# A bias that reaches the residual through an adding DMA instead of a matrix product

## The chip, the cores and the metric

The kernel runs on one core of a Trainium2 chip. The metric is the device time of one execution in microseconds (us). The core has a tensor engine (PE; PEld is its weight load), a vector engine (DVE), a scalar engine (ACT), GpSimd (POOL) and a sync engine (SP) that only issues transfers. Each engine takes its instructions in program order, and semaphores order the engines among each other. In a profile L551 is line 551 of the kernel's code.

## The reference

One transformer block over 16 sequences of 512 tokens with 512 features. The part that matters here is the second line:

```
x = L0_attn_x
x = x + attention(layernorm(x), Wqkv, bqkv, Wo, bo)      # 16 heads; ends in  out @ Wo + bo
x = x + experts(layernorm(x), router, ...)               # 32 experts, top 4; plus a shared FFN
```

So after the attention, each token's row is `x + out @ Wo + bo`: a product, a bias row that is the same for every token, and the residual x. The second layernorm reads that sum. The router then picks four experts of 32 for each token; an expert takes at most 320 rows.

## The kernel before

The kernel has two phases. The first goes over the sequences in a pipeline of 18 turns (`turns`). Turn i does three things side by side: the q, k, v projections of sequence i, the attention of sequence i-1, and the work that finishes sequence i-2: output product, second layernorm, router and shared FFN. Turns 2 to 15 hold all three kinds of work. Turn 16 has no projections any more. Turn 17 only finishes the last sequence. The second phase (`experts`) gathers the routed rows for each expert, runs the expert's products and adds the results into the output with indirect DMAs from POOL.

Every turn is cut into slots, and each engine walks the same slots and emits what a table puts there. The tables are lists of groups, `GROUPS` for the middle turns, `GROUPS_16` and `GROUPS_17` for the last two. An entry `("out", t, 4)` is the output product of the t-th 128 tokens in four slots. The second layernorm's scale, `scales2`, stands two slots behind the end of its out group on POOL. The row `x2n` that it yields stands four slots behind that end on ACT (`norm2`, L724).

For one block of 128 tokens the chain is this:

- SP loads the residual (L419) into `xres`. It first waits until the store of the sequence before (L423) has left that buffer.
- PE fills a PSUM bank: one matmul of `share` with `brow` (L551), which puts the bias there, and then the output product in four pieces. An fp32 product is made of three fp16 matmuls (L220 to L222), so 12 matmuls follow.
- DVE copies the bank out (L1036): `xres = bank * scale + xres`. It waits for the residual's load and for the last matmul. Then it takes the mean and variance of the row (L854, L855).
- POOL turns the variance into a scale (L1222, L1224, L1226), ACT writes `x2n`, and PE transposes `x2n` for the router and the FFN.

`brow` holds three fp16 parts of the bias, 32 rows each, and `share` is a constant, so the product of the two adds the bias to each of the 128 tokens with fp32's accuracy. DVE makes `brow` once, in slot 53 of turn 0 (`BV_ADDED`), by six operations (L1186 to L1191), after it has added a product of the value bias to `bo` (L1183). `bo` is a tile of 128 equal rows.

POOL's other work in this phase, in its stream around `scales2`, is the low halves of q and k (`qk_lo`, L1240), the triangular mask on the probabilities (`triangles`, L1247), and 16 small indirect DMAs per sequence that write the routing table (`scatter`, L1255). The experts' phase begins when the last 16 of these have landed and the table has been read back.

Of the kernel before, what the change touches and what calls it, by code (L numbers as in the profile page):

```python
# [15 lines left out]
P = 128  # L16
# [27 lines left out]
HS = 2.0 ** 4  # L44
BS = 2.0 ** 7

# [167 lines left out]
def both(pair, *index):  # L214
    return tuple(x[index] for x in pair)


def product(pe, out, w, x, start, stop):

    pe.matmul(out, w[0], x[0], start=start, stop=False)  # L220
    pe.matmul(out, w[0], x[1], start=False, stop=False)  # L221
    return pe.matmul(out, w[1], x[0], start=False, stop=stop)  # L222
# [8 lines left out]
def setup(nc, a, c, begin):  # L231

    with ExitStack() as ctx:
# [14 lines left out]
        def _(pool):  # L248
# [16 lines left out]
            pool.memset(c["half"][:, :], -0.5)  # L265
            pool.memset(c["share"][:, :], AS * WS / BS / HD)
            pool.memset(c["carry"][:, :], 0.0)
# [25 lines left out]
SPLIT_SLOT = {slot: place for place, slot in zip(range(3, 8), (8, 15, 22, 29, 92))}  # L293

BV_SPREAD, BV_PRODUCT, BV_ADDED = 38, 49, 53
ROW_SLOT = {slot: hg for hg, slot in enumerate((4, 12, 32, 35))}
# [18 lines left out]
def sequences(nc, a, c, ps, begin, ahead):  # L315
    with ExitStack() as ctx:
# [3 lines left out]
        xin_loaded = [sem(f"xin_loaded{t}") for t in range(TT)]  # L320
        xres_loaded = [sem(f"xres_loaded{t}") for t in range(TT)]
        out_stored = [sem(f"out_stored{t}") for t in range(TT)]

# [198 lines left out]
        def _(pe):  # L522
# [10 lines left out]
            def dense(i, slot, groups, before):  # L533
# [12 lines left out]
                if kind == "out":  # L546
                    if m == 0:
                        pe.wait_ge(aT_ready, s * HG + k + 1)
                    if k == 0:

                        pe.matmul(bank[:, :], c["share"][0:3 * HD, :], c["brow"][0:3 * HD, :], start=True, stop=False)  # L551
                    last = product(pe, bank[:, :], both(c["aT"], ALL, k, blk), both(c["wo"], ALL, k, ALL), False, k == DK - 1)
                elif kind == "xT":
# [283 lines left out]
        def _(dve):  # L837
# [188 lines left out]
            def copies(slot, groups):  # L1026
# [5 lines left out]
                if kind == "out":  # L1032
                    x1 = c["xres"][:, m, :]
                    dve.wait_ge(xres_loaded[m], (s + 1) * 16)
                    done_wait(dve, kind, m, s)
# [137 lines left out]
            def first_steps(slot):  # L1173
# [7 lines left out]
                if slot == BV_ADDED:  # L1181
                    dve.wait_ge(bv_done, 1)
                    link(dve.tensor_tensor(c["bo"][:, :], c["bo"][:, :], ps["o"][:, :], ALU.add))  # L1183

                    rest, brow = c["att"], c["brow"]
                    link(dve.tensor_scalar_mul(brow[:, :], c["bo"][:, :], BS))  # L1186
                    link(dve.scalar_tensor_tensor(rest[:, :], c["bo"][:, :], BS, brow[:, :], ALU.mult, ALU.subtract))
                    link(dve.tensor_copy(brow[HD:2 * HD, :], rest[HD:2 * HD, :]))
                    link(dve.tensor_copy(brow[2 * HD:3 * HD, :], rest[2 * HD:3 * HD, :]))
                    link(dve.tensor_tensor(rest[2 * HD:3 * HD, :], rest[2 * HD:3 * HD, :], brow[2 * HD:3 * HD, :], ALU.subtract))  # L1190
                    dve.tensor_copy(brow[2 * HD:3 * HD, :], rest[2 * HD:3 * HD, :]).then_inc(bo_ready, 1)  # L1191
                if slot in ROW_SLOT:
# [27 lines left out]
        def _(pool):  # L1220
# [30 lines left out]
            def scatter(s, n):  # L1251
                t, k = divmod(n, TOPK)
                if n == 0:
# [4 lines left out]
                    oob_is_err=False).then_inc(slots_scattered, 16)  # L1258

            def turn(i, par, proj, attn, fin, nxt):  # L1260
                plan = plan_of(i)
                for slot in range(plan.slots):
                    if attn and slot in TRI_SLOT:
                        triangles(i - 1, *TRI_SLOT[slot])
# [311 lines left out]
def transformer_block(nc, a):  # L1576
    with ExitStack() as ctx:
# [18 lines left out]
        with ExitStack() as first:  # L1596
# [33 lines left out]
            c["half"] = sb("half", [P, 1])  # L1630
            c["share"], c["brow"] = sb("share", [P, P], F16), sb("brow", [P, D], F16)
            c["stats1"], c["stats2"] = sb("stats1", [P, TT, 6]), sb("stats2", [P, TT, 6])
# [73 lines left out]
```

## Time and profile before

| what | us |
| --- | --- |
| time, median of 3 runs | 2333.48 (2331.37 to 2333.72) |
| span of the profiled execution | 2342.3 |
| PE busy | 2179.9 (93%) |
| ACT busy | 1599.2 (68%) |
| DVE busy | 1510.0 (64%) |
| POOL busy | 1037.9 (44%) |

The busy times are of the profiled execution, whose span is 8.8 us (0.4%) longer than the median of the runs. The profile gives no other time for that execution, so differences are worked out within its span and then set on the median. The page cuts the span into 40 slices of 58.6 us. PE is busy in nine tenths or more of each slice from the 4th to the 30th; slices 31 to 33 (about 1757 to 1932 us, where turns 16 and 17 run) have 8 tenths each, and slice 34 (1932 to 1991 us, where the experts begin) has 6. The whole span has 42262 instructions.

### The profile page before, as it was taken

Reading aid. Unit: us, or ns where it says so; the run is one execution under the profiler, and the core shown is the slowest. Engines: PE = TensorE matmul, PEld = TensorE weight load, DVE = VectorE, ACT = ScalarE, POOL = GpSimd, SP = SyncE. Lnnn points to the kernel's source line nnn. Section 1 sums busy time; section 2 is a strip of 40 time slices with the busy share of each in tenths; the row PEclk is TensorE's granted clock in tenths of the full one; section 3 lists DMA queues with packets and bytes.
Section 4 is the critical chain, followed back from the end, with each engine's and each line's share of the span. In section 5 each row is a group of like instructions: output and inputs, shape, how many; then the busy total and the mean of one; then the engine's idle time right before and its main releaser. Section 6 shows DMA issues by size and latency. Waiting matters only on the chain. (4 is left out here: it accounts for less than half of the span.)

```text
span 2342.3 us, 42262 instructions
## 1 busy us (share of the span) xinstructions
PE 2179.9 (93%) x14044; PEld 1141.8 (49%) x14044; DVE 1510.0 (64%) x5010; ACT 1599.2 (68%) x3889; POOL 1037.9 (44%) x1495
## 2 busy tenths in 40 slices
PE   7779999999999999999999999999998886999997
PEld 3334444444444444444444444444444334666664
DVE  5654657666666666757676666666667565766674
ACT  5457787878686777777777777777776424666664
POOL 4223134343444444343434343434343535777785
PEclk9889999999999999999999999999999997999998
DMA  7021222222222222222222212121212025999996
GB/s 237 15 74 57 61 68 73 59 77 69 65 64 64 64 64 64 64 64 64 64 64 64 74 54 82 46 82 46 82 28 82 28 99 167 248 248 248 244 253 124
DMA packets 158362, 222.41 MB, mean 95 GB/s; under 512 B 37824, under 2 KB 91168, under 8 KB 158144
## 3 DMA queue, kind: packets, MB, share of 16 engines
q1 hardware_dynamic: 128512, 176.79, 25.1%
q0 software_dynamic: 28672, 42.12, 8.8%
q8 instruction: 112, 1.84, 0.3%
q10 hardware_dynamic: 960, 0.79, 0.1%
q14 instruction: 106, 0.87, 0.1%
HBM read 112.65 MB, written 56.46 MB: 72 GB/s over the span
## 5 line engine op out<-in xcount | busy, mean ns | idle before, releaser
L763 ACT ACTIVATE junk<-junk,nmax 128x512 f32<-128x512 f32 x960 | 538.0, 570 | 145.4 <-DVE nmax L1071 141.8
L1071 DVE CUSTOM_DVE_ANT_0 junk<-scores,maskrow 128x512 f32<-128x512 f32 (+3 forms) x1024 | 464.0, 486 | 195.4 <-PE scores L599 174.3
L753 ACT ACTIVATE probs<-scores_T 128x512 f32<-128x512 f32 x640 | 376.1, 605 | 28.9 <-PE scores_T L616 27.9
L1247 POOL TENSOR_SCALAR_AFFINE_SELECT probs<-probs 128x256 f32<-128x256 f32 x512 | 195.2, 418 | 342.1 <-ACT probs L753 333.3
L1255 POOL DMA_INDIRECT slots_dram<-rec,idx x256 | 263.1, 1028 | 115.4 <-issue 81.0
L599 PE MATMUL scores<-stack_k,stack_q 96*128 96x512 f16 (+3 forms) x1024 | 249.7, 305 | 42.2 <-DVE nmax L1071 39.6
L616 PE MATMUL scores_T<-stack_q,stack_k 97*128 97x512 f16 (+3 forms) x1024 | 247.6, 304 | 28.3 <-ACT probs L753 26.0
L1240 POOL TENSOR_TENSOR split_q<-glu,split_q 128x512 f16<-128x512 f32 x64 | 76.4, 1193 | 385.9 <-ACT split_q L700 385.9
L763 ACT ACTIVATION_READ_ACCUMULATOR junk<-junk,nmax 128x1 f32 x960 | 198.7, 207 | 0.0
L220 PE MATMUL dense<-xT_hi,wqkv_hi 128*128 128x512 f16 x512 | 196.6, 384 | 1.5 <-DVE xT_lo L1042 1.5
L222 PE MATMUL dense<-xT_hi,wqkv_lo 128*128 128x512 f16 x512 | 195.3, 381 | 0.0
L221 PE MATMUL dense<-xT_lo,wqkv_hi 128*128 128x512 f16 x512 | 195.2, 381 | 0.0
L1350 POOL DMA_INDIRECT out<-ex_y,ex_sidx x96 | 155.8, 1623 | 44.9 <-issue 26.0
L616 PEld LDWEIGHTS scores_T<-stack_q,stack_k 97*128 97x128 f16 x1024 | 93.1, 98 | 165.4 <-ACT probs L753 65.5
L599 PEld LDWEIGHTS scores<-stack_k,stack_q 96*128 96x128 f16 x1024 | 96.6, 99 | 155.8 <-DVE nmax L1071 64.8
L1330 POOL DMA_INDIRECT ex_xg<-x2n_dram,ex_gidx x96 | 125.4, 1306 | 72.2 <-PE scores L1375 35.3
L625 PE MATMUL o_ps<-probs,v 128*32 128x512 f32 (+3 forms) x2048 | 151.4, 436 | 2.9 <-POOL probs L1247 2.3
L1042 DVE SCALAR_TENSOR_TENSOR xT_lo<-dense,xT_hi 128x512 f16<-128x512 f32 x128 | 87.8, 689 | 89.9 <-ACT xT_hi L689 87.4
L700 ACT ACTIVATE glu<-dense,bqk 128x512 f32<-128x512 f32 x128 | 89.5, 699 | 68.6 <-PE dense L222 68.0
L1222 POOL TENSOR_SCALAR mv<-mv 128x1 f32<-128x1 f32 x128 | 30.0, 234 | 229.4 <-DVE mv L855 225.8
L718 ACT ACTIVATE glu<-dense 128x512 f32<-128x512 f32 x64 | 38.7, 605 | 131.0 <-PE dense L222 129.7
L220 PE MATMUL dense<-sdT_hi,hT_hi 128*128 128x512 f16 x256 | 97.9, 382 | 18.0 <-DVE hT_lo L1063 17.9
(291 smaller groups left out, 5463.8 us busy)
## 6 DMA issues: line engine op xcount, KB each, us to landing
stack_q<-split_q SPq DMA_DIRECT2D x384, 64.0 KB, 2.0
stack_k<-split_k SPq DMA_DIRECT2D x372, 64.0 KB, 2.1
out<-xres SPq DMA_DIRECT2D x67, 256.0 KB, 5.5
x2n<-in_x SPq DMA_DIRECT2D x64, 256.0 KB, 3.6
xres<-in_x SPq DMA_DIRECT2D x64, 256.0 KB, 2.9
x2n_dram<-x2n SPq DMA_DIRECT2D x16, 1024.0 KB, 4.3
stack_q<-in_W_gate SPq DMA_DIRECT2D x16, 512.0 KB
stack_q<-in_W_up SPq DMA_DIRECT2D x16, 512.0 KB
```

The costliest lines, as they stand in the source:

```text
L220: pe.matmul(out, w[0], x[0], start=start, stop=False)
L221: pe.matmul(out, w[0], x[1], start=False, stop=False)
L222: return pe.matmul(out, w[1], x[0], start=False, stop=stop)
L599: last = pe.matmul(bank[:, at:at + cols], c["stack_q"][0:SROWS, hg, h, qt * P:(qt + 1) * P], c["stack_k"][0:SROWS, hg, h, 0:cols], start=T ...
L616: last = pe.matmul(bank[:, at:at + cols], c["stack_k"][0:SROWS + 1, hg, h, kt * P:(kt + 1) * P], c["stack_q"][0:SROWS + 1, hg, h, kt * P:k ...
L625: last = pe.matmul(bank[h * HD:(h + 1) * HD, kt * P:SEQ], loaded(kt, h), c["probs"][:, h, PCOL[kt]:PCOL[kt] + n], start=kt == 0, stop=kt = ...
L753: act.activation(to, at, ACT.Exp, scale=SCALE / (QS * QS)).then_inc(exp_done, 1)
L763: last = act.activation(x, x, ACT.Exp, scale=-1.0, bias=c["nmax"][:, hg % 2, m:m + 1], accum_out=c["sums"][:, hg % 2, m:m + 1])
L1071: last = dve.tensor_tensor_reduce(out=c["junk"][:, JUNK_AT[f], at:at + cols], in0=ps["scores"][f % 2][:, at:at + cols], in1=c["maskrow"][: ...
L1247: last = pool.affine_select(out=blk, in_=blk, compare_op=ALU.is_ge, fill=0.0, base=0, pattern=[[0, 2], [1, P]], channel_multiplier=-1)
L1255: pool.indirect_dma_start(out=a["slots"], out_offset=bass.IndirectOffsetOnAxis(ap=c["idx"][:, t, k:k + 1], axis=0), in_=c["rec"][:, t, k, ...
L1350: pool.indirect_dma_start(out=to, out_offset=bass.IndirectOffsetOnAxis(ap=e_["sidx"][q][:, ch:ch + 1], axis=0), in_=of, in_offset=None, co ...
```

## The change

The bias is no longer part of the output product. Instead, as soon as a block's residual has been loaded, POOL issues a DMA from the tile `bo` onto `xres` that adds instead of overwriting. DVE's copy waits for that DMA's semaphore (`bias_added`) where it waited for the load's. The constant `share`, the parts `brow`, the 64 matmuls of L551 and the six DVE operations of turn 0 are gone. The first matmul of the output product now starts the bank. The four adds of a turn stand in slots 2, 6, 10 and 14, each ahead of all else that POOL has in that slot.

```
+BIAS_SLOT = {slot: t for t, slot in enumerate((2, 6, 10, 14))}
...
+        bias_added = [sem(f"bias_added{t}") for t in range(TT)]
...
                 if kind == "out":
                     if m == 0:
                         pe.wait_ge(aT_ready, s * HG + k + 1)
-                    if k == 0:
-
-                        pe.matmul(bank[:, :], c["share"][0:3 * HD, :], c["brow"][0:3 * HD, :], start=True, stop=False)
-                    last = product(pe, bank[:, :], both(c["aT"], ALL, k, blk), both(c["wo"], ALL, k, ALL), False, k == DK - 1)
+                    last = product(pe, bank[:, :], both(c["aT"], ALL, k, blk), both(c["wo"], ALL, k, ALL), k == 0, k == DK - 1)
...
                 if kind == "out":
                     x1 = c["xres"][:, m, :]
-                    dve.wait_ge(xres_loaded[m], (s + 1) * 16)
+                    dve.wait_ge(bias_added[m], (s + 1) * 16)
...
                 if slot == BV_ADDED:
                     dve.wait_ge(bv_done, 1)
-                    link(dve.tensor_tensor(c["bo"][:, :], c["bo"][:, :], ps["o"][:, :], ALU.add))
-
-                    rest, brow = c["att"], c["brow"]
-                    link(dve.tensor_scalar_mul(brow[:, :], c["bo"][:, :], BS))
...
+                    dve.tensor_tensor(c["bo"][:, :], c["bo"][:, :], ps["o"][:, :], ALU.add).then_inc(bo_ready, 1)
...
+            def add_bias(s, t):
+                if s == 0 and t == 0:
+                    pool.wait_ge(bo_ready, 1)
+                pool.wait_ge(xres_loaded[t], (s + 1) * 16)
+                pool.dma_start(c["xres"][:, t, :], c["bo"][:, :], accum_op=ALU.add).then_inc(bias_added[t], 16)
...
                 plan = plan_of(i)
                 for slot in range(plan.slots):
+                    if fin and slot in BIAS_SLOT:
+                        add_bias(i - 2, BIAS_SLOT[slot])
                     if attn and slot in TRI_SLOT:
                         triangles(i - 1, *TRI_SLOT[slot])
```

The change moves instructions on POOL. At the head of a middle turn (turn 3 here) POOL had this order before: `split_q` and `split_k` are the low halves of q and k, `probs` the mask, and `mv` the layernorm's scale.

```order
L1240 TENSOR_TENSOR split_q<-glu,split_q 128x512
L1240 TENSOR_TENSOR split_k<-glu,split_k 128x512
L1247 AFFINE_SELECT probs<-probs 128x2x128 x4
L1222 TENSOR_SCALAR mv<-mv 128x1
L1224 TENSOR_TENSOR mv<-mv,half 128x1
L1226 TENSOR_SCALAR mv<-mv 128x1
L1222 TENSOR_SCALAR mv<-mv 128x1
```

It has this order after the change, at the same place (the code's lines are ten lower on POOL).

```order
L1254 DMA xres<-bo 128x512
L1230 TENSOR_TENSOR split_q<-glu,split_q 128x512
L1254 DMA xres<-bo 128x512
L1230 TENSOR_TENSOR split_k<-glu,split_k 128x512
L1254 DMA xres<-bo 128x512
L1237 AFFINE_SELECT probs<-probs 128x2x128 x4
L1212 TENSOR_SCALAR mv<-mv 128x1
L1214 TENSOR_TENSOR mv<-mv,half 128x1
L1216 TENSOR_SCALAR mv<-mv 128x1
L1254 DMA xres<-bo 128x512
```

Three adds now stand ahead of the first mask and the first scale, and the fourth stands between the first and the second scale.

In turn 17, the last one, POOL's stream between the table writes of sequence 14 and those of sequence 15 was four scales in a row; two of them are shown.

```order
L1222 TENSOR_SCALAR mv<-mv 128x1
L1224 TENSOR_TENSOR mv<-mv,half 128x1
L1226 TENSOR_SCALAR mv<-mv 128x1
L1222 TENSOR_SCALAR mv<-mv 128x1
L1224 TENSOR_TENSOR mv<-mv,half 128x1
L1226 TENSOR_SCALAR mv<-mv 128x1
```

After the change an add stands ahead of each.

```order
L1254 DMA xres<-bo 128x512
L1212 TENSOR_SCALAR mv<-mv 128x1
L1214 TENSOR_TENSOR mv<-mv,half 128x1
L1216 TENSOR_SCALAR mv<-mv 128x1
L1254 DMA xres<-bo 128x512
L1212 TENSOR_SCALAR mv<-mv 128x1
L1214 TENSOR_TENSOR mv<-mv,half 128x1
L1216 TENSOR_SCALAR mv<-mv 128x1
```

So here the add of block t+1 stands behind the scale of block t, for all four blocks.

## Rows read from the trace of the kernel before

**Rows 1.** Busy time of the engines, turns 3 to 14 (twelve middle turns).

```profile
core 0: us, PE busy (x) PEld busy (x) DVE busy (x) ACT busy (x) POOL busy (x), PEclk, DMA share, GB/s
297.82:1669.33 1371.51, 1321.36 (x8427) 656.08 (x8425) 909.81 (x3372) 1028.91 (x2701) 563.26 (x961) 1.00 0.24 66
```

**Rows 2.** Source line L551: count, ns min/median/max, first and last start.

```profile
L551 PE MATMUL dense<-brow,share x64: 377/379/381, 180.2 to 1883.6; 96*128 96x512 f16 x64
```

**Rows 3.** Timeline, PE, a middle turn: start, duration, line, idle before.

```profile
1094.09 0.38 PE L551 MATMUL dense<-brow,share 96*128 96x512 f16 x1
1094.31 0.38 PE L220 MATMUL dense<-wo_hi,aT_hi 128*128 128x512 f16 x1
```

**Rows 4.** Timeline, DVE, turn 0, from slot 53 on.

```profile
58.32 0.43 DVE L1186 TENSOR_SCALAR brow<-bo 128x512 f16<-128x512 f32 x1
...
61.58 0.69 DVE L854 BATCH_NORM_STATS2 stats<-x2n 128x6 f32<-128x512 f32 x1
```

**Rows 5.** Timeline, PE, turn 0, behind slot 53.

```profile
63.19 0.61 PE L599 MATMUL scores<-stack_k,stack_q 96*128 96x256 f16 x2 [4.61 <-DVE nmax L1071]
```

**Rows 6.** DMA issues of the page: KB each, median us to landing.

```profile
xres<-in_x SPq DMA_DIRECT2D x64, 256.0 KB, 2.9
```

**Rows 7.** Timeline, SP, the same middle turn: loads of blocks 2 and 3.

```profile
1095.27 0.36 SPq L419 DMA_DIRECT2D xres<-in_x  x1
...
1099.06 0.33 SPq L419 DMA_DIRECT2D xres<-in_x  x1
```

**Rows 8.** Timeline, DVE, the same turn: copies of blocks 2 and 3.

```profile
1104.55 0.69 DVE L1036 SCALAR_TENSOR_TENSOR xres<-dense,xres 128x512 f32<-128x512 f32 x1
...
1108.24 0.69 DVE L1036 SCALAR_TENSOR_TENSOR xres<-dense,xres 128x512 f32<-128x512 f32 x1 [0.67 <-PE dense L222]
```

**Rows 9.** Source lines L1330 and L1350: POOL's issue of indirect DMAs, ns min/median/max.

```profile
L1330 POOL DMA_INDIRECT ex_xg<-x2n_dram,ex_gidx x96: 902/1035/2035, 1944.1 to 2294.2; - x96
...
L1350 POOL DMA_INDIRECT out<-ex_y,ex_sidx x96: 1542/1576/2642, 1968.9 to 2332.6; - x96
```

**Rows 10.** Chain of waits at the start of the experts: start, us, what.

```profile
1940.02 1.92 DMA table<-slots_dram
...
1946.70 3.16 DMA ex_xg<-x2n_dram,ex_gidx
```

**Rows 11.** Timeline, POOL, an adding DMA near the end.

```profile
2300.63 1.54 POOL L1350 DMA_INDIRECT out<-ex_y,ex_sidx  x1 [0.30 <-issue]
```

**Rows 12.** Timeline, DVE, what waited for that DMA.

```profile
2305.22 0.17 DVE L1502 COPY ex_sidx<-slot_at 128x3 int32<-128x3 int32 x1 [0.56 <-DMA out<-ex_y,ex_sidx]
```

**Rows 13.** Timeline, POOL, the middle turn of rows 7.

```profile
1096.71 1.49 POOL L1247 TENSOR_SCALAR_AFFINE_SELECT probs<-probs 128x256 f32<-128x256 f32 x4 [0.29 <-ACT probs L753]
...
1100.34 0.27 POOL L1226 TENSOR_SCALAR mv<-mv 128x1 f32<-128x1 f32 x1
...
1103.97 0.27 POOL L1226 TENSOR_SCALAR mv<-mv 128x1 f32<-128x1 f32 x1
```

**Rows 14.** Timeline, ACT, the same turn: `x2n` of block 1.

```profile
1104.27 0.81 ACT L724 ACTIVATE x2n<-xres,mv 128x512 f32<-128x512 f32 x1
```

**Rows 15.** Timeline, PE, the same turn: transposes for the denominators.

```profile
1105.37 0.60 PE L636 MATMUL scores_T<-ident,att 128*128 128x128 f32 x4
```

**Rows 16.** Timeline, DVE, turn 16: copy of block 2.

```profile
1784.21 0.69 DVE L1036 SCALAR_TENSOR_TENSOR xres<-dense,xres 128x512 f32<-128x512 f32 x1 [0.90 <-DMA xres<-in_x]
```

**Rows 17.** Timeline, DVE, turn 17: copies of blocks 1 and 3.

```profile
1881.03 0.69 DVE L1036 SCALAR_TENSOR_TENSOR xres<-dense,xres 128x512 f32<-128x512 f32 x1 [1.17 <-PE dense L222]
...
1886.65 0.69 DVE L1036 SCALAR_TENSOR_TENSOR xres<-dense,xres 128x512 f32<-128x512 f32 x1 [1.17 <-PE dense L222]
```

**Rows 18.** Timeline, POOL, turn 17: scales 0 and 1, first table write.

```profile
1879.95 0.24 POOL L1222 TENSOR_SCALAR mv<-mv 128x1 f32<-128x1 f32 x1 [6.22 <-DVE mv L855]
...
1880.94 0.27 POOL L1226 TENSOR_SCALAR mv<-mv 128x1 f32<-128x1 f32 x1
...
1883.74 0.27 POOL L1226 TENSOR_SCALAR mv<-mv 128x1 f32<-128x1 f32 x1
...
1913.85 1.38 POOL L1255 DMA_INDIRECT slots_dram<-rec,idx  x1 [24.24 <-DVE tok L1015]
```

**Rows 19.** Timeline, ACT, turn 17: `x2n` of the last block.

```profile
1889.65 0.81 ACT L724 ACTIVATE x2n<-xres,mv 128x512 f32<-128x512 f32 x1 [2.00 <-POOL mv L1226]
```

More of the change, by code:

```diff
@@ L44 @@
 HS = 2.0 ** 4
-BS = 2.0 ** 7
 MS = 2.0 ** 15
@@ L265, in _ @@
             pool.memset(c["half"][:, :], -0.5)
-            pool.memset(c["share"][:, :], AS * WS / BS / HD)
             pool.memset(c["carry"][:, :], 0.0)
@@ L1182, in first_steps @@
                     dve.wait_ge(bv_done, 1)
-                    link(dve.tensor_tensor(c["bo"][:, :], c["bo"][:, :], ps["o"][:, :], ALU.add))
-                    rest, brow = c["att"], c["brow"]
-                    link(dve.tensor_scalar_mul(brow[:, :], c["bo"][:, :], BS))
[L1187 to L1191, printed above, removed]
+                    dve.tensor_tensor(c["bo"][:, :], c["bo"][:, :], ps["o"][:, :], ALU.add).then_inc(bo_ready, 1)
                 if slot in ROW_SLOT:
@@ L1630, in transformer_block @@
             c["half"] = sb("half", [P, 1])
-            c["share"], c["brow"] = sb("share", [P, P], F16), sb("brow", [P, D], F16)
             c["stats1"], c["stats2"] = sb("stats1", [P, TT, 6]), sb("stats2", [P, TT, 6])
```

## The prediction

> **What bounds the kernel now.** I first read the busy times of the middle turns. PE is busy 1321.36 of 1371.51 us over twelve turns, 96% at full granted clock, while POOL is busy 41% [rows 1]. A middle turn lasts 114.3 us and is as long as its PE work. Then I read the removed line and its surroundings: 64 matmuls [rows 2], each 0.22 us ahead of the next matmul's start, with no idle time around them [rows 3]. Then turn 0, where DVE makes the bias parts from 58.32 to 61.58 [rows 4] and PE idles 4.61 us until DVE is through [rows 5]. Then the way of a residual: how long a load takes [rows 6], when it is issued [rows 7], and when the copy uses it [rows 8]. Then POOL's nearest kin of the new DMA [rows 9 to 12], and what stands behind it on POOL [rows 13 to 15]. Last come turns 16 and 17 [rows 16 to 19], where PE no longer bounds; there the reader is to see which engine a copy waits for and what waits for the copy.
>
> **What is removed.** Turns 2 to 15 have 14 x 4 = 56 of the 64 matmuls. Each takes one step of 0.22 us out of PE's stream [rows 3], and PE has no idle time there that could absorb it: 56 x 0.22 = 12.1 us (with 0.2165 as the mean step). The other 8 stand in turns 16 and 17, where copies will wait for the add; I count them as nothing. In turn 0 the six DVE operations take 61.58 - 58.32 = 3.3 us [rows 4]. PE waits longer than that for DVE right behind them [rows 5], so 3.3 us go from the path. Gains: 15.4 us.
>
> **What one add takes.** Call A the time from the start of POOL's issue to the landing, when the copy may start. No row shows a DMA between two tiles on the chip. The lower bound is a gather of half the size, which landed 3.16 us after its issue began to count [rows 10]. The nearest row is an adding DMA on POOL: its issue begins at 2300.63 [rows 11], and who waits for it starts at 2305.22 [rows 12], 4.6 us. The longest issue of that kind took 2.64 against its own 1.54 [rows 9, 11], so the upper bound is 4.6 + 1.1 = 5.7. The add goes to a tile and not to DRAM, so I place it a little under the adding row: gather without its issue, 3.16 - 1.04 = 2.1, plus the adding kind's issue of 1.58 gives 3.7; the middle of 3.7 and 4.6 is 4.2. That is A; 3.2 and 5.7 are kept.
>
> The Trainium skill (DMA: Bandwidth & Descriptors, section "Anatomy of one DMA — SWDGE (gpsimd) path") fits such a DMA with 2.0 us plus its bytes over 436 GB/s, an estimate of 2.6 us for 256 KB. The gather's 3.16 us for half of that [rows 10] is longer, so the row stands; with 2.6 the case is the first rival's.
>
> **Middle turns: is the add hidden?** The loads of blocks 2 and 3 are issued at 1095.27 and 1099.06 [rows 7] and land 2.9 us later [rows 6], at 1098.2 and 1102.0. Their copies start at 1104.55 and 1108.24 [rows 8], 6.4 and 6.2 us on; I take blocks 0 and 1 to be no tighter. So an add of 4.2 us, even of 5.7, ends before its copy, if POOL issues it at once. But POOL waits in order: behind the third add, which cannot start before 1098.2, stand a mask that ran at 1096.71 and the first scale that ended at 1100.61 [rows 13]. With an issue of 1.6 us the mask runs from 1099.8 to 1101.3 and the scale ends at 1102.6, if its pieces keep their lengths. The fourth add waits till 1102.0 and then for POOL, and holds it to 1104.2; the second scale, which ended at 1104.24 [rows 13], then ends at 1105.4. ACT wrote `x2n` of block 1 at 1104.27 [rows 14]; it comes about 1.1 us late, and with it ACT's stream. PE's next need of ACT and DVE is at 1105.37 [rows 15]. PE itself is up to 0.9 us earlier by then (four steps). ACT has reserves of some tenths, so I take 0.25 us per turn, 14 x 0.25 = 3.5 us. Bounds: nothing, if ACT catches up, and the whole gain, 14 x 0.87 = 12.1, and slightly beyond if A is 5.7.
>
> Here a page speaks against the change. The Trainium skill (SBUF — State Buffer, section "Who interferes with whom") says that VectorE in a two-port mode locks GpSimd out of a shared port, and that GpSimd's writing of descriptors suffers by it. In the rows the same issue took 1542 ns at least and 2642 at most [rows 9], which agrees in direction; what it would do is the second rival.
>
> **Turn 16.** Here the copy of block 2 waited 0.90 us for its load, the load and no matmul being last [rows 16], and I take the other three to follow their loads closely as well. There the add lies on DVE's path with its whole length. The loads do not wait for one another's copies, so the four delays do not add up: one delay of 4.2 us less some slack. I take +3.5, with 0 and 5.7 as bounds.
>
> **Turn 17.** Here copies waited for PE and not for loads [rows 17]. But in POOL's order the add of block t+1 stands behind the scale of block t, and that scale needs the copy of block t, which now needs the add of block t. So the four blocks go one after another: add, copy, statistics, scale, next add. Copy 0 keeps its place: POOL idles for 6.22 us ahead of its scale [rows 18], and the first add fits there. The first scale ends at 1880.94 + 0.27 = 1881.21 [rows 18]; add 0.1 and A: copy 1 starts at 1885.5 instead of 1881.03. From a copy to the end of its scale (1883.74 + 0.27) are 1884.01 - 1881.03 = 2.98 us [rows 17, 18], so a round is 2.98 + 0.1 + 4.2 = 7.3 us, where the copies stood 2.81 apart. Copy 3 starts at 1885.5 + 14.6 = 1900.1 instead of 1886.65 [rows 17]: 13.5 us late, or 3A + 0.85; 10.4 with A = 3.2 and 18.0 with 5.7. What comes behind copy 3 is the end of the chain: `x2n` of the last block waits for its scale [rows 19], then router and routing on DVE, and POOL waits 24.24 us for DVE until it can write the table at 1913.85 [rows 18], then the table is read back and the first gather goes out [rows 10]. Nothing else in that stretch can start earlier, so I count +13.5 in full.
>
> **Sum.** -12.1 - 3.3 + 3.5 + 3.5 + 13.5 = +5.1 us. The profiled span is 2342.3; as this is 0.4% above the median of the runs, and the change is an absolute one, I set it on the median: 2333.5 + 5.1 = 2338.6 us. A measurement of this kernel can tell 0.2% from no change, 4.7 us, so "the same" reaches from 2328.8 to 2338.2, and the forecast lies just above.
>
> **Rivals.**
> - *The adds are quick* (0.17). A is 3.2 or less, and POOL's waits in the middle turns cost nothing. Turn 17 costs 10.4 and turn 16 some 2.7: -15.4 + 13.1 = -2.3, 2331 us. With the page's 2.6 turn 17 costs 8.65 and the sum is 2329.4. For it: POOL is busy 41% only [rows 1]. Against: the adding row's 4.6 [rows 11, 12].
> - *The middle turns pay too* (0.20). POOL's issue is drawn out (2.64 instead of 1.58 [rows 9]), or its waits hold masks and scales longer than ACT's reserves; the gain of 12.1 goes there, and A is nearer to 5.7. With a loss of 8 to 12 there, and turn 17 at 13.5 to 18: -15.4 + 10 + 4.5 + 15.7 = +14.8, 2346 to 2355 around 2348. For it: 56 more issues on a POOL that works in order, and triangles behind an add that waits for a load. Against: the slack of 6 us at the copies.
> - *Turn 17 does not set the end* (0.08), the other side: faster. If the experts' start waits for something else than the last routing, such as their weights' loads, the 13.5 us are hidden, and the sum is -15.4 + 3.5 = -11.9, 2321.6 us. It decides if that other thing ends 13 us after the routing. Against: the chain of waits goes through the table [rows 10], and POOL waits for DVE there [rows 18].
> - *PE's steps are not passed on* (0.10). The turns are held by ACT or DVE just beneath PE, and the 12.1 us turn into waits of PE: -3.3 + 20.5 = +17.2, 2350.7 us. Against: PE's 96% [rows 1]. That the change does not do what it says belongs here too: the 56 matmuls are gone, so only their worth can be nothing.
>
> **How the numbers follow.** The forecast's own range, with A from 3.7 to 4.9 and the middle turns from 0 to 6, is 2334 to 2344 and has 0.45. The range for 8 in 10 reaches down into the quick case and up into the dear ones: 2327 to 2353. Faster by over 0.2% (below 2328.8): most of the third rival and some of the quick case, 0.13. Slower (above 2338.2): the second and fourth rival, 0.30, and a good half of the forecast, 0.25: 0.55. The same: 0.32.
>
> **What would show each step.** L551 is gone, and the middle turn's period falls from 114.3 to between 113.4 and 113.7 us; if it stays, the fourth rival is right. PE's idle 4.61 us in turn 0 falls to about 1.3. The issue of an add takes 1.5 to 1.6 us and lands 4.2 after its start. In turn 17 the copies stand 7.3 us apart instead of 2.81, each waiting for the DMA; if they stand 2.8 apart, the largest term is wrong. In turn 16 copies wait for the add. The first gather's start, less the start of turn 17, grows by about 13 us. A middle-turn copy that waits for the add would show the second rival.

## The result and the profile after

The changed kernel takes 2371.97 us (median of 4 runs, 2364.86 to 2374.92), the kernel before 2332.43 us in the same comparison. The ratio is 1.0169, 95% interval 1.0157 to 1.0181: 39.5 us slower, where 5.1 us slower was forecast with a range that ended at 2353.

The profiled execution is the fastest of the four runs, with a span of 2363.1 us. The lines of the page that answer to the table of before:

```profile
span 2363.1 us, 42192 instructions
PE 2170.1 (92%) x13980; PEld 1135.0 (48%) x13980; DVE 1518.2 (64%) x5004; ACT 1600.2 (68%) x3889; POOL 1095.8 (46%) x1558
```

PE is busy 9.8 us less, as the 64 matmuls are gone, and the span grew all the same. So PE waits more.

The new instruction, by its source line (count, ns min/median/max; then what POOL waited for ahead of it and who waited for it, in us and times):

```profile
L1254 POOL DMA_DIRECT2D xres<-bo x64: 866/924/1126, 171.4 to 1902.8; - x64
  DMA xres<-in_x: 284.9, 50
  DVE xres L1034: 29.9, 10
DMA to landing us min/median/max: 3.3/4.3/7.9
```

An add lands 4.3 us after its issue began, near the 4.2 that was taken. POOL, which works in order, stood 284.9 us ahead of adds until a residual had landed. DVE's copies waited for adds only 10 times, and in the twelve middle turns 5 times and 3.0 us in all. So it is not the copies that pay there.

The twelve middle turns of [rows 1] (from the copy of sequence 1's first block to that of sequence 13), after:

```profile
293.44:1676.02 1382.58, 1314.92 (x8379) 650.81 (x8377) 919.14 (x3373) 1029.67 (x2701) 605.31 (x1009) 1.00 0.29 74
```

They take 1382.6 us instead of 1371.5. PE's busy time in them fell by 6.4 us, and its idle time rose from 50.2 to 67.7 us. PE's waits in the same twelve turns, before and then after (us in total, times, longest):

```profile
PE scores_T L616 <- ACT probs L753: 8.2, 24, 0.4
PE scores_T L636 <- ACT probs L753: 6.6, 12, 1.1
```

```profile
PE scores_T L634 <- ACT probs L751: 24.7, 24, 2.7
PE scores_T L614 <- ACT probs L751: 8.2, 24, 0.4
ACT x2n L722 <- POOL mv L1216: 25.0, 18, 2.9
```

The only wait of PE that grew is that of the denominators' transposes (line 636, now 634) for ACT, by 18.1 us. The last row is ACT's own new wait: it stands ahead of `x2n` until POOL has the scale.

A second profile of the kernel before (described below) has a span of 2328.2 us, in agreement with its runs. The first one, which the prediction read, lost 12 us in turns 16 and 17. Against the second profile, cut at the first copy of a sequence:

| stretch | before (second profile) | after | difference |
| --- | --- | --- | --- |
| to the first copy of sequence 0 | 183.1 | 180.2 | -2.9 |
| 13 middle periods, to the first copy of sequence 13 | 1485.0 | 1495.8 | +10.8 |
| to the first copy of sequence 15 (turns 15 to 17) | 196.7 | 206.7 | +10.0 |
| to the first gather | 65.2 | 82.7 | +17.5 |
| to the end | 398.2 | 397.7 | -0.5 |
| span | 2328.2 | 2363.1 | +34.9 |

The middle periods of the changed kernel differ from turn to turn, from 113.3 to 118.0 us. In the longest of them PE waited 2.69 us ahead of the transposes, and right behind that wait the granted clock was 0.50, its level of 1.2 GHz, in a stretch that no middle turn of the kernel before has (a row of PE's timeline, and columns of rows 1):

```profile
1568.01 0.63 PE L634 MATMUL scores_T<-ident,att 128*128 128x128 f32 x4 [2.69 <-ACT probs L751]
1569.00:1572.00 3.00, 3.00 (x8) 1.06 (x7) 0.46 (x2) 2.82 (x9) 1.50 (x5) 0.50 0.04 7
```

So a long wait of PE can cost more than itself, though not each does (one of 2.63 us in another turn is not followed by such a stretch). The kernel with early slots below has the same middle turns; its profile shows three such turns (117.3 to 118.3 us), each behind a wait of 2.0 to 3.0 us, and its 13 periods take 1503.0 us, 7.2 more than here. The other three runs of the changed kernel are 7 to 10 us longer than the profiled one, which fits, but they have no profile.

### The profile page after: what moved, and what is told of

It reads as the page before. It is cut to its first block and busy times, and to the rows that moved or that the text cites. A ratio compares the mean times of both kernels' runs of the same rounds, so it can differ in the third digit from the quotient of the medians.

```text
span 2363.1 us, 42192 instructions
## 1 busy us (share of the span) xinstructions
PE 2170.1 (92%) x13980; PEld 1135.0 (48%) x13980; DVE 1518.2 (64%) x5004; ACT 1600.2 (68%) x3889; POOL 1095.8 (46%) x1558
## 5 line engine op out<-in xcount | busy, mean ns | idle before, releaser
L751 ACT ACTIVATE probs<-scores_T 128x512 f32<-128x512 f32 x640 | 375.4, 605 | 54.4 <-PE scores_T L614 54.2
L219 PE MATMUL dense<-xT_hi,wqkv_hi 128*128 128x512 f16 x512 | 196.7, 384 | 1.5 <-DVE xT_lo L1040 1.5
L1254 POOL DMA_DIRECT2D xres<-bo x64 | 59.5, 930 | 285.3 <-DMA xres<-in_x 284.9
L219 PE MATMUL dense<-sdT_hi,hT_hi 128*128 128x512 f16 x256 | 97.5, 381 | 17.8 <-DVE hT_lo L1061 17.6
```

Source lines behind the costliest of these rows:

```text
L751: act.activation(to, at, ACT.Exp, scale=SCALE / (QS * QS)).then_inc(exp_done, 1)
```

## The experiments

Two losses are to be explained, the middle turns and the last two. Each experiment is an edit of the changed kernel. "Period" is the mean time from a sequence's first copy to the next one's, over 13 periods. The median of the kernel before lies between 2329.7 and 2332.4 us in the comparisons, so the loss of a kernel is its difference from the kernel before in its own comparison; the changed kernel loses 39.5 us.

**Later slots in the middle turns.**

```
-                    if fin and slot in BIAS_SLOT:          # 2, 6, 10, 14
+                    if fin and slot in adds:               # turns 2 to 15: 5, 9, 13, 17
```

> The adds of turns 2 to 15 stand in slots 5, 9, 13 and 17 instead of 2, 6, 10 and 14, three slots later; turns 16 and 17 as in the changed kernel. Theory (POOL's order: an add that waits for its residual holds the masks and scales behind it, ACT's x2n comes late, and PE's denominator transposes wait for ACT): the loads have landed when POOL reaches an add, PE's waits ahead of L634's transposes fall from 24.7 us over twelve turns to about 7 as before, the middle period falls from about 115.2 to 113.4 to 113.8 us, and the time falls by 18 to 25 us, to 2347 to 2354. Rival (the adds' traffic or their issue slows the other transfers and engines): the period stays near 115 and the time near 2372. Second rival (the adds now land too late): copies wait for them, and the time is above 2372.

2349.6 us (2348.28 to 2350.7), a loss of 19.9 us, so 19.7 are regained; ratio to before 1.0083 (1.0066 to 1.0100). The period is 114.08 us and PE's wait ahead of the transposes 10.3 us instead of 24.7, both a little more than foretold. So where POOL meets the adds decides most of the loss in the middle turns; 0.7 us per turn stay over the 113.39 that the next kernels show. The reason that was foretold missed: the loads have not landed when POOL reaches the adds (it waits 230.3 us for them in twelve turns, 228.7 in the changed kernel), and ACT waits as long for scales (25.6 us, 25.0). But the mask of slot 11 now runs ahead of the third add, and 20.3 us of ACT's wait stand ahead of `x2n` of block 1 and only 5.3 ahead of that of block 0, where the changed kernel has 4.3 and 20.7.

**Early slots in turn 17.**

```
+                    adds = ...                             # turn 17: 0, 1, 2, 6
```

> Only turn 17 differs from the changed kernel: its adds stand in slots 0, 1, 2 and 6, so that three of the four are ahead of the first scale. Theory (in turn 17 add, copy, statistics, scale and next add go one after another): the copies stand 2.8 us apart again, the time from the first copy of the last sequence to the first gather falls from 82.7 to about 66 to 68 us, and the time falls by 13 to 17 us, to 2355 to 2359. Rival (the end is set by something else that began late): the copies move together but the first gather does not, and the time stays near 2372.

2354.5 us (2353.38 to 2357.57), a loss of 24.7 us, so 14.8 are regained; ratio 1.0104 (1.0087 to 1.0121). The first three copies stand 2.7 and 2.8 us apart, the fourth 5.9 us behind; from the first copy to the first gather are 69.9 us instead of 82.7, where 66 to 68 were foretold. The rounds in turn 17 are shown.

**The waits without the DMA.**

```
                 pool.wait_ge(xres_loaded[t], (s + 1) * 16)
-                pool.dma_start(c["xres"][:, t, :], c["bo"][:, :], accum_op=ALU.add).then_inc(bias_added[t], 16)
...
-                    dve.wait_ge(bias_added[m], (s + 1) * 16)
+                    dve.wait_ge(xres_loaded[m], (s + 1) * 16)
```

> POOL waits for each residual in the same slots as in the changed kernel, but issues no DMA; the copies wait for the load, and the bias is left out of the result. Theory (the wait in POOL's order is the cost in the middle turns): the middle period is 114.8 to 115.3 us as in the changed kernel, PE's waits ahead of L634 are as long; turn 17 has no rounds, since its loads are early, so the time is 13 to 17 us under the changed kernel, 2355 to 2359. Rival (traffic and issue of the adds are the cost): the period is 113.3 to 113.5, and the time 15 us under the kernel before, near 2317 to 2320.

2319.9 us (2318.6 to 2321.49), ratio 0.9957 (0.9943 to 0.9971). The theory missed. The period is 113.39 us, in nearly every turn the same, and ACT's wait for POOL's scale is 3.9 us instead of 25.0. A wait for the loads by itself costs the middle turns nothing. This kernel also shows what the removed matmuls are worth: 114.23 - 113.39 = 0.84 us per turn.

**The DMA without the waits.**

```
-                pool.wait_ge(xres_loaded[t], (s + 1) * 16)
-                pool.dma_start(c["xres"][:, t, :], c["bo"][:, :], accum_op=ALU.add).then_inc(bias_added[t], 16)
...
+                if s > 0 or t > 1:
+                    pool.wait_ge(bias_added[t % 2], (s * 2 + t // 2) * 16)
...
+                pool.dma_start(to, words if t % 2 else words[:, 0:416], accum_op=ALU.add).then_inc(bias_added[t % 2], 16)
...
-                    dve.wait_ge(bias_added[m], (s + 1) * 16)
+                    dve.wait_ge(xres_loaded[m], (s + 1) * 16)
```

> POOL issues its adds in the same slots, with the same tile size (every second one 208 instead of 256 KB), from a weight tile onto tiles that nobody reads, and waits for no residual, only for the add two before; the copies wait for the load, and the bias is left out of the result. Theory (the wait is the cost): the middle period is 113.4 to 113.8 us, and the time is 2317 to 2324, 8 to 15 us under the kernel before. Rival (traffic and issue are the cost): the period is 114.8 to 115.3, the time 2350 or more.

2323.75 us (2321.21 to 2325.66), ratio 0.9974 (0.9964 to 0.9983), period 113.39. The DMA by itself costs nothing in the middle turns either, but here it goes out at other times, as no load holds it back (the first add of a turn 21 us ahead of the first copy, not 6.8). Its traffic is felt all the same: the load of block 2 takes 4.08 us instead of 3.03 with the waits alone, and the store of block 3 takes 3.96 instead of 3.27; but no instruction of POOL waits for a load. So the loss needs both, and something couples them.

It stands in SP's timeline of a middle turn (start, duration; L420 loads a residual, L424 stores an output). First the changed kernel, then the one with the waits alone:

```profile
1091.93 0.58 SPq L420 DMA_DIRECT2D xres<-in_x  x1
1092.56 0.45 SPq L424 DMA_DIRECT2D out<-xres  x1
1096.62 0.33 SPq L420 DMA_DIRECT2D xres<-in_x  x1
1097.00 0.43 SPq L424 DMA_DIRECT2D out<-xres  x1
1101.39 0.33 SPq L420 DMA_DIRECT2D xres<-in_x  x1
```

```profile
1081.56 0.58 SPq L420 DMA_DIRECT2D xres<-in_x  x1
1082.19 0.45 SPq L424 DMA_DIRECT2D out<-xres  x1
1085.62 0.33 SPq L420 DMA_DIRECT2D xres<-in_x  x1
1086.00 0.43 SPq L424 DMA_DIRECT2D out<-xres  x1
1089.32 0.33 SPq L420 DMA_DIRECT2D xres<-in_x  x1
```

SP takes store, load, store, load in turn, and a load waits until the store of its own buffer has landed. So a store that takes longer makes every later load late. From a store to the load behind it are 4.06 and 4.39 us in the changed kernel, and 3.43 and 3.32 with the waits alone. In POOL's timeline of the same middle turn of the changed kernel the adds of blocks 0, 1, 2 and 3 are:

```profile
1091.40 0.99 POOL L1254 DMA_DIRECT2D xres<-bo  x1 [14.72 <-DMA xres<-in_x]
1096.18 0.91 POOL L1254 DMA_DIRECT2D xres<-bo  x1 [2.52 <-DMA xres<-in_x]
1099.72 0.87 POOL L1254 DMA_DIRECT2D xres<-bo  x1 [1.44 <-DMA xres<-in_x]
1100.32 1.76 POOL L1237 TENSOR_SCALAR_AFFINE_SELECT probs<-probs 128x256 f32<-128x256 f32 x4
...
1103.18 0.27 POOL L1216 TENSOR_SCALAR mv<-mv 128x1 f32<-128x1 f32 x1
...
1104.37 0.94 POOL L1254 DMA_DIRECT2D xres<-bo  x1 [0.93 <-DMA xres<-in_x]
```

The adds of blocks 0 and 1 (1091.40 and 1096.18; such adds land after 4.6 and 4.4 us in the mean of twelve turns) lie beside the stores at 1092.56 and 1097.00. The load of block 2 goes out late by it, and behind the third add, which waits for that load, stand the first mask and the first scale (it ends at 1103.18 + 0.27). Block 3's load is late too, and the second scale stands behind the fourth add. The next three kernels test this.

Which of the two scales PE pays for, ACT's and PE's timelines of this turn tell:

```profile
1103.48 0.81 ACT L722 ACTIVATE x2n<-xres,mv 128x512 f32<-128x512 f32 x1 [1.21 <-POOL mv L1216]
1104.90 1.06 ACT L751 ACTIVATE probs<-scores_T 128x512 f32<-128x512 f32 x2
1106.68 0.81 ACT L722 ACTIVATE x2n<-xres,mv 128x512 f32<-128x512 f32 x1 [0.72 <-POOL mv L1216]
```

```profile
1106.10 0.63 PE L634 MATMUL scores_T<-ident,att 128*128 128x128 f32 x4 [0.96 <-ACT probs L751]
```

ACT waits 1.21 us for the first scale and writes `x2n` of block 0; behind that stand the exponentials (L751) for which PE's transposes wait; `x2n` of block 1 comes only behind them. So PE pays for the first scale. In each of the twelve turns PE's wait here is ACT's wait ahead of block 0's `x2n` less 0.09 to 0.25 us, 17.8 us of 20.7 in all. In the kernel with later slots, five turns have over 1 us of waiting ahead of block 1's `x2n` and at most 0.4 ahead of block 0's, and PE waits at most 0.2 us there.

**The copies' own wait taken away.**

```
+                if s > 0 or t > 1:
+                    pool.wait_ge(bias_added[t % 2], (s * 2 + t // 2) * 16)
                 pool.wait_ge(xres_loaded[t], (s + 1) * 16)
-                pool.dma_start(c["xres"][:, t, :], c["bo"][:, :], accum_op=ALU.add).then_inc(bias_added[t], 16)
+                to, cols = (c["bo"], 512) if t % 2 else (c["scratch"], 416)
...
+                pool.dma_start(to[:, 0:cols], words[:, 0:cols], accum_op=ALU.add).then_inc(bias_added[t % 2], 16)
...
-                    dve.wait_ge(bias_added[m], (s + 1) * 16)
+                    dve.wait_ge(xres_loaded[m], (s + 1) * 16)
```

> POOL waits for each residual and then issues an add in the same slots as in the changed kernel, but from a weight tile onto tiles that nobody reads (256 KB and 208 KB in turn); the copies wait for the load alone, and the bias is left out of the result. So the order on POOL and the traffic are those of the changed kernel, and only the copies' wait for the add is gone. Theory (a loop: the adds' traffic slows the stores of the last sequence's blocks 2 and 3, the loads behind them on SP come late, POOL waits for them and holds masks and scales): stores of blocks 2 and 3 take 4.0 to 4.5 us instead of 3.3, the middle period is 114.8 to 115.5 us, and the time is 2350 to 2362, the changed kernel less some 10 to 17 us of turn 17. Rival (it is the copies that wait for the adds): the period is 113.4, the time 2318 to 2325.

2367.9 us (2362.39 to 2369.55), ratio 1.0152 (1.0137 to 1.0168), period 116.13. The stores take 4.24 and 4.17 us, as foretold; the period and the time lie above what was foretold. No copy waits for an add here, and the middle turns are as bad as in the changed kernel or worse. The landing of the adds is not what costs there. One thing is not as in the changed kernel: POOL also waits for the add two before, and its third add begins 0.54 us behind the landing of its load instead of 0.29. Four of the 13 periods (117.6 to 118.8 us) have a stretch at a granted clock of 0.50, where the changed kernel's profile has one; the other nine take 115.3 us in the mean, against 114.8.

**A sixteenth of the traffic.**

```
-                to, cols = (c["bo"], 512) if t % 2 else (c["scratch"], 416)
+                to, cols = (c["bo"], 32) if t % 2 else (c["scratch"], 32)
```

> As shadow_add, but each add moves 32 columns (16 KB) instead of 512 or 416: the same waits and the same number of issues on POOL, a sixteenth of the traffic; the bias is left out of the result. Theory (traffic is needed for the loop): stores of blocks 2 and 3 take 3.3 us as before, the middle period is 113.4 to 113.7, the time 2319 to 2326. Rival (POOL's issue of about 0.9 us behind each wait is what makes masks and scales late): the period is as in shadow_add, near 115, and the time 2350 or more.

2338.6 us (2337.08 to 2339.82), ratio 1.0032 (1.0020 to 1.0044), period 114.17. Both answers missed by a part: the store of block 2 falls from 4.24 us to 3.36 and that of block 3 from 4.17 to 3.42 (means over twelve turns), as the theory wants, and the period falls by 2.0 us; but 0.78 us over 113.39 remain with next to no traffic. So what POOL does behind each wait costs something by itself, and the traffic costs more on top.

**POOL adds by an operation of its own, in the same slots.**

```
-                pool.dma_start(c["xres"][:, t, :], c["bo"][:, :], accum_op=ALU.add).then_inc(bias_added[t], 16)
+                pool.tensor_tensor(c["xres"][:, t, :], c["xres"][:, t, :], c["bo"][:, :], ALU.add).then_inc(bias_added[t], 1)
```

> As pool_add (POOL adds the bias by a tensor operation, no DMA), but in the changed kernel's own slots, 2, 6, 10 and 14 of every finishing turn. Theory (two parts of the loss in the middle turns: POOL's time behind a wait for a load, some 0.8 us per turn, and the adds' traffic, some 1.7 to 2): the traffic is gone and the stores take 3.3 us, but POOL spends 1.3 us behind each wait, so the period is 113.9 to 114.5 us. In turn 17 the rounds of add, copy, scale come back, but with 1.3 instead of 4.3 us in each: copies 4.2 to 4.6 us apart, and the first gather some 4 to 6 us later after the first copy than in pool_add (65.9 us). Time 2333 to 2343. Rival (without traffic POOL's order costs nothing): period 113.4 and time below 2328.

2331.6 us (2329.44 to 2334.01), ratio 1.0008 (0.9998 to 1.0017): no difference from before. Period 113.79 and the time, both a little under what was foretold; copies in turn 17 are 4.2 us apart and the gather 71.1 us behind the first copy, as foretold. Without traffic the place of the adds on POOL costs 0.4 us per turn. A part of it may be DVE's: its busy time of the twelve turns is 936.4 us, against 911.1 with the waits alone, as some small operations of its routing work took 1.1 us instead of 0.2 beside POOL's. No run takes that apart.

Eight kernels side by side, in the order in which the first scale ends (means over turns 3 to 14, the period over 13; the store from its issue to its landing, the load's landing and the scale's end counted from the first copy of the turn):

| kernel | store of block 2, us | load of block 2 lands | first scale ends | period, us |
| --- | --- | --- | --- | --- |
| before (second profile) | 3.21 | +0.38 | +2.99 | 114.23 |
| adds without waits | 3.21 | +1.61 | +3.00 | 113.39 |
| waits alone | 3.27 | +0.65 | +3.58 | 113.39 |
| later slots | 4.60 | +2.32 | +4.83 | 114.08 |
| waits, POOL's own operation | 3.18 | +0.67 | +4.87 | 113.79 |
| waits, 16 KB adds | 3.36 | +0.80 | +5.10 | 114.17 |
| changed kernel | 4.45 | +2.04 | +6.09 | 115.06 |
| waits, large adds to other tiles | 4.24 | +2.35 | +6.84 | 116.13 |

ACT is through with what stands ahead of block 0's `x2n` at +4.4 us (4.38 to 4.75 in these kernels), so in the kernel before it has a reserve of 1.4 us there. A first scale that ends earlier costs nothing: both such kernels without the matmuls have 113.39. One that ends later makes the period longer, by 0.4 and 0.7 us at +4.8 to +4.9, by 1.7 at +6.09 and by 2.7 at +6.84. So the late load, the wait and the issue add up on POOL, and what goes beyond ACT's reserve is paid.

**Both sets of slots.**

```
-                    if fin and slot in BIAS_SLOT:          # 2, 6, 10, 14
+                    if fin and slot in adds:               # turns 2 to 15: 5, 9, 13, 17; turn 17: 0, 1, 2, 6
```

> The later slots of mid_later in turns 2 to 15 and the early slots of tail_early in turn 17 together. If the two costs are separate, their gains add up: 2372 - 22.4 - 17.5 = 2332 us, 2329 to 2337, which is the kernel before within 0.3%. If they overlap, the time stays above 2340.

2338.4 us (2335.2 to 2340.69), ratio 1.0032 (1.0018 to 1.0045), just above what was foretold. It loses 6.8 us, so 32.8 are regained, where the two edits alone regain 19.7 and 14.8: the gains add up nearly in full. Period 114.19, first copy to gather 69.7 us. The stores still take 4.49 us: later slots remove what stands behind the adds, not the traffic.

**The kernel before, a second profile.** Nothing is edited.

> The kernel before once more, for a second profile: the first one's span of 2342.3 us is 10 us above the runs without it. Theory (that execution lost its time in one place): the middle period is again 114.28 us, and a shorter span of 2328 to 2332 comes from turns 16 and 17, where the first profile had 208.9 us from the copy of sequence 13 to that of sequence 15. Rival (every profiled execution of this kernel is slower): the span is again above 2340.

Period 114.23, span 2328.2; from the first copy of sequence 13 to that of sequence 15 it has 196.7 us instead of 208.9. So the first profile's surplus sat in that one stretch. Its two rows, first and second profile (columns of rows 1):

```profile
1669.33:1878.22 208.89, 185.00 (x1180) 90.09 (x1178) 132.05 (x512) 133.01 (x354) 86.62 (x140) 0.96 0.17 48
```

```profile
1668.10:1864.70 196.60, 180.41 (x1179) 88.83 (x1177) 132.20 (x511) 133.32 (x354) 86.31 (x140) 0.97 0.18 51
```

DVE, ACT and POOL have the same work in both; PE is 4.6 us busier and waits 7.7 us longer in the first. What disturbed that execution is open.

**Two candidates.** The first has POOL's own operation in slots 6, 10, 14 and 18, behind the masks and scales that the earlier slots held up.

```
+                    adds = ...       # turns 2 to 15: 6, 10, 14, 18; turn 16: 5, 10, 15, 20; turn 17: 0, 1, 2, 6
```

> A candidate: POOL adds the bias tile to the loaded residual by a tensor operation of its own instead of a DMA, in slots 6, 10, 14 and 18 of the middle turns (5 before a copy), 5, 10, 15 and 20 of turn 16, and 0, 1, 2 and 6 of turn 17. The operation should take some 1.2 us, as that on two tiles of the same size does (L1240). Theory (traffic and the long way of the add were the cost): no add traffic, stores of 3.3 us, period 113.4 to 113.7, tail as before, and the time 2316 to 2324, 0.3 to 0.6% under the kernel before. Rival (POOL's order alone suffices once an add takes POOL 1.2 us): the period is 114 or more and the time 2328 or more.

2323.5 us (2318.99 to 2325.11), ratio 0.9963 (0.9949 to 0.9977): faster than before. Period 113.39, tail 65.9, but 203.4 us from sequence 13 to 15.

The second keeps that in turns 2 to 15 and lets DVE add in the last two, where POOL's waits for late loads hold its masks.

```
+                    if s >= BATCH - 2:
+                        dve.wait_ge(xres_loaded[m], (s + 1) * 16)
+                        dve.tensor_tensor(x1, x1, c["bo"][:, :], ALU.add).then_inc(bias_added[m], 1)
```

> A candidate: as pool_add in turns 2 to 15 (POOL adds the bias by a tensor operation in slots 6, 10, 14 and 18), but in turns 16 and 17 POOL has no adds; there DVE adds the bias tile to the residual just ahead of its copy (0.7 us each). Theory (in turns 16 and 17 POOL's waits for the loads cost time: 203.4 us from the copy of sequence 13 to that of sequence 15 in pool_add, 196.7 in the second profile of the kernel before): that stretch falls to 196 to 200 us, the middle period stays at 113.4, the tail at 65 to 67, and the time is 2315 to 2321. Rival (DVE's own four additions, or the loads, cost as much): the time stays at 2323 or above.

2315.0 us (2313.67 to 2317.46), ratio 0.9931 (0.9917 to 0.9944), 16.7 us under the kernel before: about the gain from the removed matmuls and from turn 0 that the prediction counted (15.4). Its middle turns and its span:

```profile
span 2311.9 us, 42192 instructions
291.80:1652.50 1360.70, 1310.88 (x8379) 651.20 (x8377) 910.58 (x3372) 1030.23 (x2701) 617.63 (x1009) 1.00 0.24 67
```

Twelve turns take 1360.7 us instead of the 1371.5 of [rows 1], PE's idle time is 49.8, as before, and from sequence 13 to 15 are 196.4 us.

## Why the prediction was wrong, step by step

**The matmuls, right.** 0.87 us per turn were taken out of PE's stream by the step in [rows 3]; 0.84 came out wherever nothing else was lost. The rival that PE's steps are not passed on falls.

**Turn 0, right.** 3.3 us by [rows 4]; PE's idle 4.61 us of [rows 5] fall to 1.23, and the first copy comes 2.9 us earlier in the profiled run (180.2 against 183.1), and at 178.2 to 180.3 in the other kernels without the six operations.

**The add's time, right in size, in part by luck.** 4.2 us taken, 4.3 measured; but the issue was put at 1.58 by the kin in [rows 9] and took 0.92, and the rest was put at 2.6 and took 3.4, so two misses of 0.7 cancelled. The estimate of 2.6 us by the Trainium skill (DMA: Bandwidth & Descriptors, "Anatomy of one DMA — SWDGE (gpsimd) path") is below the shortest of the 64, 3.3; the measurement stands. The Trainium skill's rule that VectorE can lock GpSimd out of a port while it writes descriptors (SBUF — State Buffer, "Who interferes with whom") was weighed as a rival's reason; the longest issue is 1126 ns at a median of 924, so no issue was drawn out here as that rival had it.

**The middle turns, wrong; this is the step that failed.** The prediction took 0.25 us per turn, 3.5 us for 14. In the profiled run it is 115.06 - 113.39 = 1.67 us per turn, 23 us for 14, and the gain of 12 us turned into a loss. The chain was named rightly in kind: add, scale, `x2n` on ACT, the transposes of [rows 15] on PE. Two things in it were wrong.

First, the delay was read at the wrong `x2n`. The prediction followed the fourth add and the second scale to block 1's `x2n` in [rows 14] and put that 1.1 us late. ACT's timeline of the same turn of the kernel before has block 0's `x2n` and the exponentials that the transposes wait for ahead of it:

```profile
1101.90 0.80 ACT L724 ACTIVATE x2n<-xres,mv 128x512 f32<-128x512 f32 x1
...
1103.31 1.06 ACT L753 ACTIVATE probs<-scores_T 128x512 f32<-128x512 f32 x2
```

So it is the third add and the first scale that PE pays for. By the prediction's own working that scale ends at 1102.6, already 0.7 us behind the start of block 0's `x2n`. ACT's reserves, "some tenths" there, are 1.4 us at this place, and the first scale came 3.1 us later.

Second, the loads were left at the places of [rows 7]. They moved: block 2's landed 2.04 us behind the first copy instead of 0.38 before and 0.65 with the waits alone, because the adds' 256 KB each slow the stores that the loads wait for. The prediction had looked at what stands behind an add on POOL, but not at what shares the DMA engines with it. The kernels with the parts apart show that the wait alone costs nothing, and neither does the traffic of adds that wait for no load: 113.39 in both. It takes a late load and a POOL that stands in order behind it, together more than ACT's reserve.

**Turn 16, wrong in size.** 3.5 us were taken, 10.0 measured, 6.1 of them up to the first copy of this turn. That copy waited 6.65 us for its add (timeline of DVE, turn 16; before, [rows 16] had 0.90 for a load at block 2), and none of the other three idled for an add:

```profile
1787.08 0.69 DVE L1034 SCALAR_TENSOR_TENSOR xres<-dense,xres 128x512 f32<-128x512 f32 x1 [6.65 <-DMA xres<-bo]
```

The first profile was disturbed in exactly this stretch and showed it 12 us too long. That POOL waits for loads in turn 16 costs some 6 to 7 us even without a DMA: from the copy of sequence 13 to that of sequence 15 are 203.4 us with POOL's own operation and 196.4 with none on POOL, 201.0 with the waits alone and 194.6 with adds that wait for no load. The rest was not taken apart.

**Turn 17, right in mechanism, short in size.** The rounds are there (DVE's copies in turn 17 after, against [rows 17]):

```profile
1882.69 0.69 DVE L1034 SCALAR_TENSOR_TENSOR xres<-dense,xres 128x512 f32<-128x512 f32 x1 [1.76 <-DMA xres<-bo]
1893.55 0.69 DVE L1034 SCALAR_TENSOR_TENSOR xres<-dense,xres 128x512 f32<-128x512 f32 x1 [9.22 <-DMA xres<-bo]
1899.85 0.69 DVE L1034 SCALAR_TENSOR_TENSOR xres<-dense,xres 128x512 f32<-128x512 f32 x1 [4.66 <-DMA xres<-bo]
1906.12 0.69 DVE L1034 SCALAR_TENSOR_TENSOR xres<-dense,xres 128x512 f32<-128x512 f32 x1 [4.63 <-DMA xres<-bo]
```

Two rounds last 6.3 us, not 7.3, since those adds landed after 3.3 us; the first lasts 10.9. Copy 3 stands 23.4 us behind copy 0 instead of 8.4, so it is 15.0 us late, where 13.5 were taken. The first round's add was in flight while the experts' weights were being loaded (stretches of the timeline of after, columns of rows 1, the DMA share being the last but one):

```profile
1885.60:1893.60 8.00, 3.98 (x19) 1.60 (x17) 0.05 (x1) 0.81 (x1) 0.98 (x2) 0.96 0.99 309
1896.00:1900.00 4.00, 0.00 (x0) 0.00 (x0) 0.15 (x1) 0.81 (x1) 1.30 (x3) 0.50 0.38 66
```

With the DMA engines 99% busy it landed after 7.9 us; at 38% one took 3.3. The second row also shows PE without a matmul and the granted clock at 0.50, its level of 1.2 GHz. From copy 3 to the gather are 59.3 us, against 56.8 in the second profile of before. Of these 2.5 us, 1.4 lie between the last table write and the reading of the table (6.4 us instead of 5.0; also 6.5 with early slots, but 5.0 with POOL's own operation). The mean granted clock of the stretch is 0.79 against 0.85, which may be the other 1.1; no run isolates either. The rival that turn 17 does not set the end falls: with early adds the first gather moved 12.8 us forward, and 14.8 us of the time were regained.

**The sum.** By terms, forecast against the profiles' difference: PE and turn 0 together -15.4 against -13.8 (2.9 in turn 0, 13 periods of 0.84); the middle turns' loss +3.5 against +21.7 (13 periods of 1.67); turn 16 +3.5 against +10; turn 17 +13.5 against +17.5 up to the first gather. With the -0.5 behind it these are the +34.9 of the two profiles. The nearest rival, that the middle turns pay too, named as one of two causes the waits that hold masks and scales longer than ACT's reserves; it gave them 8 to 12 us and ended at 2355.

## What to carry to other kernels

A DMA put behind a wait on an engine that works in order costs what stands behind it, and a new transfer costs what shares the DMA engines with it; where the one feeds the other (add slows store, store holds load, load holds the add's engine), each looks free alone and the two together do not. So move the waits of before by the delay that the new traffic makes, before reading their slack, and read the slack at the very instruction that the bounding engine waits for: here the first block's `x2n` with 1.4 us, and not the second's. For one vector onto a tile of 256 KB already on the chip, an operation of an engine with idle time (1.27 us on POOL, 0.68 on DVE, as medians) did here what the adding DMA took 4.3 us for, and placed behind the urgent work it was free in the middle turns (113.39).

## What the runs showed of the hardware

An adding DMA between two tiles of 256 KB took 0.92 us of POOL for its issue and landed 3.3 us after its start at a DMA share of 0.38, 4.3 in the median, and 7.9 beside the weight loads at a DMA share of 0.99. In the kernels with such adds behind waits for loads, the stores of blocks 2 and 3, 256 KB each to DRAM, took 4.0 to 4.6 us instead of 3.2 to 3.3 (means of twelve turns). At 16 KB per add they took 3.4.

In the kernel with POOL's own operation in the changed kernel's slots, a small operation of DVE (L945) that began at 1087.56 took 1.13 us, to the end of POOL's add (1087.34, 1.27 us); with the waits alone it takes 0.22.
